# A ring of 23 slots, earlier end fills and seven give-backs in a two-layer MoE kernel

### What is the reference?

```python
x = x + _L0_conv_ref(_ln_c(x), w_qkv, w_out, b_out)      # linear attention, eight heads
t = _to_tokens(x)
t = t + _L0_ffn_ref(_ln_t(t), Wr, W1, W2)                # top 2 of 8, gelu
x = _from_tokens(t, x)
x = x + _L1_conv_ref(_ln_c(x), gamma, beta)              # whitening in groups of 32 channels
t = _to_tokens(x)
t = t + _L1_ffn_ref(_ln_t(t), Wg, W1, W2)                # top 2 of 8, silu
...
def _moe_forward(...):
    logits = xf @ Wr
    w, idx = top_k(softmax(logits), 2)
    for each expert e:
        out += gate[:, e] * (act(xf @ W1[e]) @ W2[e])
```

### What does the change do?

The ring has 23 buffers instead of 20. The end fills stand ahead of the loads of the second level (slot 9) instead of the third (slot 25). During the third level's scatters seven slots are given back instead of four, after scatters 7, 9 and 11 to 15. Combining begins at slot 60 instead of 58. In layer 0's first route VectorE normalises block 0 and GpSimd block 1 only; the statistics follow after all four updates are added, the ranks are made one block later on TensorE, and the maximum over k is taken in one piece behind the slots. The semaphores of the result loads are shared by both layers.

```diff
--- before.py
+++ after.py
@@ -57,8 +57,8 @@
 MOST_CLASSES = max(len(classes) for layer in CLASS_ENDS for classes in layer)
 RESULTS = tuple((((0, 4), LEVEL_STARTS[l][-1] + E), ((4, 6), TOPK * 24 + E - 1), ((6, 7), TOPK * 28 + E - 1))
                 for l in range(LAYERS))
-RING = 20
-END_FILL_LEVEL = 2
+RING = 23
+END_FILL_LEVEL = 1
 CAP = TOKENS + P
 SPARE_ROW = E * CAP
 SPARES = E - 1
@@ -67,12 +67,12 @@
 PAIRS = TILES * P * TOPK
 DUMMY = (E + SPARES) * P
 CENTRE_BLOCKS = 1
-COMBINE_AT = (58, 58)
+COMBINE_AT = (60, 60)
 STEPS_PER_SLOT = 5
 EARLY_STORES = 4
 LATE_NORM_AT = 2
 WARM_BEFORE_SLOTS = (0, 12)
-GIVE_BACK_AMONG = (((), (), (12, 13, 14, 15), tuple(range(16))), ((), (), (12, 13, 14, 15), tuple(range(16))))
+GIVE_BACK_AMONG = (((), (), (7, 9, 11, 12, 13, 14, 15), tuple(range(16))), ((), (), (7, 9, 11, 12, 13, 14, 15), tuple(range(16))))
 
 
 LN_C_EPS, LN_T_EPS = 1e-6, 1e-5
@@ -120,7 +120,7 @@
 X_LOADS = [(0, 0, BLK), (0, BLK, GT - BLK), (1, 0, GT)]
 
 NORMS = {("conv",): [Norm(0, 1), Norm(1, GB), Norm(GB, BLOCKS)],
-         ("route", 0): [Norm(0, 2, pool=BLK), Norm(2, GB, act=BLK), Norm(GB, BLOCKS, act=BLK)],
+         ("route", 0): [Norm(0, 1, dve=BLK), Norm(1, 2, pool=BLK), Norm(2, GB, act=BLK), Norm(GB, BLOCKS, act=BLK)],
          ("whiten",): [Norm(0, 4, act=BLK), Norm(4, 8, dve=2, act=2)],
          ("route", 1): [Norm(0, 2, act=BLK), Norm(2, 4, act=BLK), Norm(4, 8, act=BLK)]}
 
@@ -344,7 +344,7 @@
         y_ready = sem("y_ready")
 
         returned = [sem(f"returned{r}") for r in range(RING)]
-        y_pair_loaded = {(l, b): sem(f"y_pair_loaded{l}{b}") for l in range(LAYERS) for b in range(BLOCKS)}
+        y_pair_loaded = [sem(f"y_pair_loaded{b}") for b in range(BLOCKS)]
         pair_summed = sem("pair_summed")
         combined = sem("combined")
         mean_done = sem("mean_done")
@@ -454,7 +454,7 @@
                     at = b % 6
                     if at != b:
                         sp.wait_ge(combined, l * BLOCKS + at + 1)
-                    sp.dma_start(y_pair[:, at * BLK:(at + 1) * BLK], rows[:, b * BLK:(b + 1) * BLK]).then_inc(y_pair_loaded[l, b], 16)
+                    sp.dma_start(y_pair[:, at * BLK:(at + 1) * BLK], rows[:, b * BLK:(b + 1) * BLK]).then_inc(y_pair_loaded[b], 16)
 
             def store_out(b):
                 g, w = b // GB, b % GB * BLK
@@ -624,7 +624,7 @@
 
             add_out_bias(0)
             add_out_bias(1)
-            normalise_rows(NORMS["route", 0][0])
+            normalise_rows(NORMS["route", 0][1])
             for l in range(LAYERS):
                 backs = give_backs(l)
                 if l:
@@ -776,7 +776,7 @@
             turn_attn(0)
             project_qkv(1, lambda b: gates(0, 0) if b == 2 else None)
             attend(1)
-            second_level = NORMS["route", 0][1]
+            second_level = NORMS["route", 0][2]
             norms = share_norm(second_level, second_level.blocks)
             turn_attn(1, norms)
             run(norms)
@@ -1084,7 +1084,7 @@
             attend(0)
             pe.wait_ge(consts_ready, 1)
             project_out(0)
-            project_qkv(1, lambda b: rank(0, 0) if b == 1 else None)
+            project_qkv(1, lambda b: rank(0, 0) if b == 2 else None)
             attend(1)
             project_out(1)
             slots(0)
@@ -1425,7 +1425,7 @@
                 for b in blocks:
                     tiles, at = slice(b * BLK, (b + 1) * BLK), b % 6 * BLK
                     pair = y_pair[:, at:at + BLK]
-                    dve.wait_ge(y_pair_loaded[l, b], 16)
+                    dve.wait_ge(y_pair_loaded[b], 16 * (l + 1))
                     nc.vector.tensor_tensor(pair[:, :, 0, :], pair[:, :, 0, :], pair[:, :, 1, :], ALU.add).then_inc(pair_summed, 1)
                     yield
                     dve.wait_ge(pair_summed, l * BLOCKS + b + 1)
@@ -1535,15 +1535,15 @@
             attend(0)
             for b in range(GB):
                 add_update(0, b)
-                if b < GB - 1:
-                    update_stats(0, b)
-            dve.wait_ge(update_added, GB)
-            tile_stats(slice(BLK * (GB - 1), BLK * GB))
-            run(together(pick_experts(0, 0), find_scale(slice(0, GT), LN_T_EPS, counts=2)))
+            for b in range(GB):
+                update_stats(0, b)
+            run(together(pick_experts(0, 0), find_scale(slice(0, GT), LN_T_EPS, counts=3)))
             find_gaps(0, 0)
-            max_k_early(1, 12 * CG)
+            first_norm = NORMS["route", 0][0]
+            dve.wait_ge(norm_scale_ready, first_norm.number)
+            normalise_block(first_norm, 0)
             run(together(find_slots(0, 0), find_gates(0, 0)))
-            max_k(1, 12 * CG)
+            max_k(1)
             add_bias_logit(1)
             attend(1)
             run(schedule(0, 0))
```

### Where does the old version spend its time?

One profiled execution on the slowest core, in us unless ns is written; L12 is line 12 of the kernel. 1 busy time (PEld: TensorE's weight loads), 2 busy tenths in 40 slices (PEclk: granted clock), 3 DMA queues, 4 the chain that ended last, 5 costly groups with the idle time before them and its releaser, 6 DMA issues.

```text
span 491.4 us, 11507 instructions
## 1 busy us (share of the span) xinstructions
PE 401.3 (82%) x3100; PEld 376.8 (77%) x3100; DVE 266.1 (54%) x1023; ACT 232.0 (47%) x509; POOL 307.9 (63%) x358
## 2 busy tenths in 40 slices
PE   4988787499958999999748376658999599999990
PEld 2586386499958999999728376657999599999890
DVE  5956757878312333346865869648853133332751
ACT  3974656474533554545455312226545154555450
POOL 6420577778777777775500705777777777777651
PEclk9999979699997999999959669759999899999997
DMA  6920011323233233374284001131413322335644
GB/s 220 343 66 1 0 50 52 96 68 88 75 106 94 77 96 108 108 238 147 78 264 121 0 2 33 49 100 60 104 59 97 105 79 86 104 106 160 244 162 144
DMA packets 40939, 51.47 MB, mean 105 GB/s; under 512 B 7888, under 2 KB 28752, under 8 KB 40752
## 3 DMA queue, kind: packets, MB, share of 16 engines
q1 hardware_dynamic: 32240, 32.90, 23.4%
q0 software_dynamic: 8640, 17.84, 10.6%
HBM read 28.79 MB, written 21.92 MB: 103 GB/s over the span
## 4 chain that ended last, share of the span: by engine, by line
PE 49%; DVE 25%; DMA 7%; issue 6%; SPq 6%; POOL 3%; ACT 2%; DVEq 1%; POOLq 0%
PE psum L989 17%; PE psum L1003 17%; DVE stats L1144 5%; DMA result<-qkv 3%; POOL result L620 3%; DMA qkv<-result 3%; PE psum L962 2%; PE psum L976 2%; PE psum L896 2%; SPq L471 2%; SPq L442 2%; PE psum L929 2%; DVE x_sb L1246 1%; PE psum L885 1%; SPq L443 1%
## 5 line engine op out<-in xcount | busy, mean ns | idle before, releaser
L620 POOL DMA_INDIRECT result<-qkv x142 | 140.0, 986 | 54.6 <-issue 28.1
L609 POOL DMA_INDIRECT slot_x<-xn,slot x128 | 127.7, 998 | 59.0 <-issue 32.9
L989 PE MATMUL psum<-xg_t,w_tile 128*128 128x128 f32 x1136 | 155.0, 281 | 5.1 <-DVE xg_t L1454 4.3
L1003 PE MATMUL psum<-w_sb,h_t 128*128 x1136 | 153.1, 279 | 0.0
L989 PEld LDWEIGHTS psum<-xg_t,w_tile 128*128 128x128 f32 x1136 | 141.9, 196 | 7.6 <-DVE xg_t L1454 6.7
L1003 PEld LDWEIGHTS psum<-w_sb,h_t 128*128 128x128 f32 x1136 | 140.5, 195 | 0.6
L758 ACT ACTIVATE h_t<-psum 128x512 f32<-128x512 f32 x142 | 84.7, 596 | 110.0 <-PE psum L989 109.3
L1454 DVE COPY xg_t<-psum 128x128 f32<-128x128 f32 x142 | 41.2, 290 | 155.1 <-PE psum L976 147.5
L764 ACT ACTIVATE qkv<-psum,qkv 128x128 f32<-128x128 f32 x142 | 52.1, 367 | 45.8 <-PE psum L1003 45.4
L1455 DVE COPY w_tile<-w_sb 128x512 f32 x142 | 60.9, 429 | 0.2 <-issue 0.2
L976 PE MATMUL psum<-ident,qkv 128*128 128x128 f32 x142 | 39.4, 280 | 12.4 <-DMA qkv<-slot_x 12.4
(11 more groups left out here) (223 smaller groups left out, 445.9 us busy)
## 6 DMA issues: line engine op xcount, KB each, us to landing
qkv<-slot_x SPq DMA_DIRECT2D x142, 65.0 KB, 1.9
qkv<-result SPq DMA_DIRECT2D x16, 512.0 KB, 4.7
w_sb<-in_L_ffn_W SPq DMA_DIRECT2D x2, 2048.0 KB, 11.0
result<-qkv POOLq DMA_INDIRECT x142, 2.4
slot_x<-xn,slot POOLq DMA_INDIRECT x128, 2.3
out<-x_sb SPq DMA_DIRECT2D x8, 256.0 KB, 4.6
slot_x<-empty SPq DMA_DIRECT2D x16, 65.0 KB, 1.8
x_sb<-in_x SPq DMA_DIRECT2D x1, 1024.0 KB, 8.4
```

Source lines behind the costliest of these rows:

```text
L609: nc.gpsimd.indirect_dma_start(slot_x[l], bass.IndirectOffsetOnAxis(ap=slot[:, k, t:t + 1], axis=0), xn[:, t, :], None).then_inc(dispatche ...
L620: nc.gpsimd.indirect_dma_start(result[l], bass.IndirectOffsetOnAxis(ap=xg.bitcast(I32)[:, n % RING, AIM:AIM + 1], axis=0), y[:, n % RING, ...
L989: last = nc.tensor.matmul(bank[2 + o][:, t * P:(t + 1) * P], w1_tile[:, o, t * P:(t + 1) * P], xg_t[:, o, :], start=True, stop=True)
L1003: last = nc.tensor.matmul(bank[4 + o][:, 0:C], h_t[:, o, t * P:(t + 1) * P], w2_sb[:, e, t * C:(t + 1) * C], start=t == 0, stop=t == FT - 1)
```

### What were the times without the change?

| | |
|---|---|
| time, median of 3 (lowest to highest) | 495.93 us (495.51 to 496.6) |
| profiled execution: time, span | 493.18 us, 491.4 us |
| mean granted TensorE clock | 0.917 |
| busy PE, DVE, ACT, POOL | 401.3, 266.1, 232.0, 307.9 us |
| scatters on GpSimd (L609) | 128, mean 998 ns |
| give-backs on GpSimd (L620) | 142, mean 986 ns |
| slot load, issue to landing, median | 1.9 us |
| scatter and give-back, issue to landing, median | 2.3 and 2.4 us |

### Faster or slower?

Run time went down by 0.95%.

| | median us | ratio to the kernel before (95% interval) |
|---|---|---|
| before | 496.26 (495.51 to 497.1) | |
| changed | 491.40 (490.84 to 492.69) | 0.9905 (0.9879 to 0.9932) |

The change makes the kernel 4.9 us faster, by 0.7 to 1.2%. The traced executions differ by less: 491.16 us (span 489.4) against 493.18 us (span 491.4). The experiments come back to that. A ratio leaves out executions more than 1.5% above the fastest of the same kernel; there was one, at 500.05 us.

A forecast was written before the change was run, and what follows sets the result against it. TensorE's expert slots were taken as fed by GpSimd's scatters and give-backs; the moved stop, clock losses, later combining and VectorE steps summed to 1 to 5 us gained, likeliest about 2.7: 493.2 us, range 489.5 to 496.4.

The forecast's parts named there:

- What bounds the stop at slot 25: SyncE's queue: load 24 needs give-back 4, then eight end fills take 8.5 us; TensorE stops 6.6 and 5.8 us.
- GpSimd's queue sets slot 41: Last level's scatters and give-backs on GpSimd let slot 41 start at about 177.8 and 416.2 us.
- Two us gained a layer by moving the stop: TensorE's stop moves from slot 25 to slot 41, which starts 2 us earlier in each layer.
- the clock after each new stop: TensorE's clock may fall after the new stops as after the old; counted at 0 to 2 us each.
- The seven give-backs: Three more give-backs during the third level's scatters put the last level 3.8 us later on GpSimd.
- The head start of layer 0: The new order in layer 0's first route starts GpSimd's scattering about 1.5 us before 61.37.
- Combining from slot 60: Combining at slot 60 instead of 58 avoids about 1 us of stop a layer.
- VectorE steps left behind layer 0: Later combining leaves two more VectorE steps behind layer 0, costing 1.5 us.

### Why was the prediction right on the total and wrong on several terms?

The forecast was 493.2 us, 2.7 us faster, in a range of 489.5 to 496.4; the time is 491.4, 4.9 us faster. The main cause of the gain is two separate things. Layer 0's first route in the new order, alone, made the kernel 2.8 us faster (ratio 0.9942, 0.9907 to 0.9977). Ring, fills, give-backs and later combining, alone, made it 1.7 us faster (0.9962, 0.9937 to 0.9986). Together they give 4.5 of the 4.9 us. The part at which the change chiefly aims, TensorE's stop for slot loads, gave nothing that lasts. So it is in part luck that the time fell into the range: the forecast took most of its gain from the moved stop and counted the route order only as a first scatter that comes 1.5 us earlier, and its misses had opposite signs. Within the second part, no run changed the ring or the start of combining alone.

Distances between the same events, in us, from a trace of the kernel before whose time, 495.78 us, is close to its median (495.84) and from the changed kernel (491.16 us):

| stretch | before | changed | difference |
|---|---|---|---|
| first turn of k to the ranks of layer 0's second route | 66.5 | 64.05 | -2.5 |
| to layer 0's last down product | 150.7 | 149.5 | -1.2 |
| to the first product with the whitening matrix | 42.3 | 43.6 | +1.3 |
| to the ranks of layer 1's last route | 40.5 | 38.8 | -1.7 |
| to layer 1's last down product | 157.0 | 155.85 | -1.2 |
| to the end | 11.8 | 12.4 | +0.6 |

The start lies at 25.03 and 25.14 us, so the sum is 4.6 us.

**What bounds the stop at slot 25: right in outcome, half right in cause.** The prediction named give-back 4 and the end fills behind it in SyncE's queue. The stop is gone. But with only the fills put back to their old place the changed kernel took 491.28 us, the same: load 24 no longer waits for give-back 4, and then SyncE has the time for the fills while the third level's scatters still run. Where the fills stand is worth nothing beside the larger ring and seven give-backs.

**GpSimd's queue sets slot 41: right, and its times in part by luck.** Forecast for slot 41 were 177.8 and 416.2 us; measured were 177.08 and 414.76 us. From the first scatter of the last level to slot 41 the forecast had 43.7 us, and the traces 44.1 and 44.3. That scatter was to come 2.3 and 3.8 us later than before and came 1.2 and 1.8 us later: the way there on GpSimd grew by more than the 3.8 us of three give-backs, but it began 3.3 us earlier in layer 0, where 1.5 was counted, and 2.6 us earlier in layer 1 (295.80 against 298.42), where nothing was. Each scatter and give-back in GpSimd's queue costs 0.97 + 0.30 us. In layer 1 the span from its first scatter to its last went from 109.0 us to 113.8 (295.80 to 409.59) with seven give-backs, and to 109.3 with four. The Trainium skill, "DMA: Bandwidth & Descriptors", section "SWDGE vs HWDGE vs iDMA", says that software on GpSimd computes the descriptors of the DMAs which it issues; the 0.97 us of busy time for each scatter and give-back agrees.

**Two us gained a layer by moving the stop: the step that failed.** Slot 41 was to begin 2 us earlier in each layer, less 0 to 2 us for the clock after each new stop. Its old start in layer 0 was taken as about 180 us; it was 181.76. With the whole change but the new route order, slot 41 of layer 0 began 1.9 us earlier than before (179.83 against 181.76), but then TensorE ran at half clock: from the start of slot 41 to that of slot 43 6.2 us passed instead of 3.8, and slot 43 stood 0.5 us behind the kernel before. In layer 1 slot 41 began at the same time as before (418.30 against 418.39) and slot 43 2.6 us later. The clock took 2.4 and 2.7 us there, and 2.0 and 2.6 in the changed kernel. It had taken as much after the old stop of layer 0, where the first two slots took 6.1 us, but that loss was already in the old start of slot 41, while the new one comes behind the new start: comparing the two starts leaves it out. The new stops were also no shorter: 6.9 and 9.0 us against 6.6 and 5.8. The granted clock in layer 1 was 0.50 from 414 to 420 us in the changed kernel, behind 9.0 us without a matmul; that is the lower of the two levels, 1.2 GHz against 2.4.

**The seven give-backs: priced in the sum, but too low.** They were counted as 3.8 us later scatters beside a gain; the span from first scatter to last grew by 4.8 us in layer 1. With four instead of seven and all else changed the kernel takes 485.38 us. On the same chip the kernel with seven, its end fills in the old place, takes 491.28 us: 5.9 us more. The ring of 23 doesn't need them: with four, the waits for slot loads are 4.8 us in all, against 15.9. What the later scatters cost is the stop and the slow slots behind it, twice. How the 5.9 us divide is shown only in part, since the one trace with four give-backs is of its slowest execution (489.01 us), with stops of 2.2 and 2.8 us at slot 60 and about half clock behind them.

**The head start of layer 0: the other term that was mis-sized.** It was put at 1.5 us, on GpSimd's side alone. In the traces the first scatter comes 3.2 us earlier, and the softmax of the second half of the images 1.3 us earlier as well, because the four updates are added to x without statistics between them. TensorE's next products of q, k and v wait for these sums: ScalarE's second pair of copies begins at 47.16 us instead of 48.61, and the last copy 1.6 us earlier (57.3 against 58.9). The k maximum in one piece then takes 0.3 us of that back. Of the 2.5 us of that stretch these are 1.3; the rest is less time at the lower clock in the attention behind it, which differs from run to run (0.2 to 1.2 us).

**Combining from slot 60: right in the traces, and in layer 1 larger than forecast.** Forecast was 1 us of stop a layer. In three traces of the kernel before the stops at slot 58 were 0.8 to 0.9 us in layer 0 and 1.2, 2.2 and 2.3 us in layer 1, the last with 3 us at half clock behind it. The changed kernel has neither. Forecast for the VectorE steps left behind layer 0 were 1.5 us; measured were 1.3, and another 0.6 us at the end of layer 1, which the prediction had left out. No run changed the start of combining alone.

**Not foreseen: 1.7 us in layer 1's routes.** The 24 filler products between the ranks and the next update (48 records, L962) run once at half clock. In all three traces of before and with the route order alone it is the second group that is slow. It takes 7.2 us, and the next updates stand behind it. In every kernel that combines from slot 60 it is the first group, and the second takes 5.6. Two lines each, before and with everything but the route order:

```profile
295.94 5.58 PE L962 MATMUL psum<-ones,ident 128*128 128x128 f32 x48
...
307.10 7.21 PE L962 MATMUL psum<-ones,ident 128*128 128x128 f32 x48
```

```profile
296.57 7.21 PE L962 MATMUL psum<-ones,ident 128*128 128x128 f32 x48
...
307.74 5.58 PE L962 MATMUL psum<-ones,ident 128*128 128x128 f32 x48
```

The granted clock says the same: 1.00 from 296 to 301 us and 0.76 from 307 to 314 in the first kernel, 0.66 and 1.00 in the second. Against the trace of 495.78 us the whole change without the route order gains 1.5 us of span (492.5 against 494.0), so these 1.7 us are as large as all that it gains there. What differs ahead of the products is the stretch from the slots of layer 0 to the whitening, longer by 1.3 us where more VectorE steps are left. That this decides which group is slow is likely, but no run changed it alone. The Trainium skill, "TensorE: Matmul & The Clock Gate", section "What's actually happening", says that the clock depends on recent activity and that the same kernel sees a different number of slow matmuls from run to run; the traces agree: in three traces of the kernel before the granted clock from 458 to 461 us was 1.00, 0.83 and 0.50.

### To carry to other kernels

When one queue issues both the work that feeds a stage and the work that frees its buffers, price every entry by what stands behind it: three give-backs put ahead of a level's scatters moved a stop instead of removing it, and taking them out again was worth more (5.9 us) than the whole change. Removing a wait is worth the distance to the next resource that is late, less what the clock takes after the new stop. And judge a gain of one per cent by medians of many executions and by distances inside several traces, since two single traces of the same kernel differed by 4.1 us of span, nearly as much as the change gained.

### What was not expected of the hardware?

- The same kernel, traced three times, had spans of 491.4, 494.0 and 495.5 us with granted clocks of 0.917, 0.908 and 0.906. A stop of 2.25 us was followed by half clock and one of 1.17 us was not; in another trace a stop of 2.23 us was followed by 0.66 from 460 to 465 us. With four give-backs a stop of 2.16 us was followed by 0.52 from 219 to 222 us.
- The same 48 filler records take 5.6 or 7.2 us, and which of the two groups is slow differed between kernels in which neither they nor anything near them had been changed.
- Stops of 6.9 and 9.0 us were both followed by 3.7 us for the first slot instead of 1.9.
